# One-hot rows of the first router moved from GpSimd to VectorE, and the first loads of FFN2 reordered over two DMA queues

### Which function is being tuned?

```python
def _L0_ffn_ref(token_inputs, Wg, W1, W2):            # 8 experts, D 1024, H 4096
    logits = einsum('bnd,de->bne', token_inputs, Wg)
    expert_idx = argmax(softmax(logits))
    mask = one_hot(expert_idx, 8)
    pos = cumsum(mask, axis=1) * mask - mask          # place of a token in its expert
    keep = mask * (pos < capacity)                    # capacity = N // 8
    dispatch = keep[..., None] * one_hot(pos, capacity)
    expert_inputs = einsum('bnd,bnec->becd', token_inputs, dispatch)
    h = gelu(einsum('becd,edh->bech', expert_inputs, W1))
    expert_outputs = einsum('bech,ehd->becd', h, W2)
    return einsum('becd,bnec->bnd', expert_outputs, combine)

x = x + 0.5 * _L0_ffn_ref(_layernorm(x), Wg, W1, W2)
x = x + _L0_attn_ref(_layernorm(x), ...)   # in-projection, silu, h = a*h + u scan, gate, out-projection, + its input
x = x + 0.5 * _L0_ffn_ref(_layernorm(x), Wg, W1, W2)
```

### What was edited?

Three parts. In the router, the four GpSimd instructions that make `RK` for a chunk become one VectorE instruction of 128x512, with a semaphore `s_rkd` of its own; GpSimd keeps `VHI` and `VLO`. ScalarE's queue issues W1 blocks 0 to 5 of FFN2's first step at the head of the last turn of the recurrence, once the last in-projection is done. SyncE's queue issues blocks 6 and 7, then waits for the scatters and issues the first two row tiles, and only then the eight W2 blocks.

```diff
--- before.py
+++ after.py
@@ -242,6 +242,7 @@
         s_slot = sem("s_slot")
         s_jq = sem("s_jq")
         s_rk = sem("s_rk")
+        s_rkd = sem("s_rkd")
         s_ls = sem("s_ls")
         s_idr = sem("s_idr")
         s_xg = [sem(f"s_xg{i}") for i in range(4)]
@@ -447,7 +448,6 @@
 
             def v1_load(j, hb):
                 if j == 0:
-                    sp.wait_ge(s_p, 16 * NCH)
                     sp.wait_ge(s_yy, 32)
                 else:
                     sp.wait_ge(s_h5, (j - 1) * 32 + 4 * (hb + 1))
@@ -467,13 +467,13 @@
                 sp.dma_start(out=W2[hb][:], in_=w2b[(j * 8 + hb) * 128:(j * 8 + hb + 1) * 128, :]
                              ).then_inc(s_c2[hb], 16)
 
-            for hb in range(8):
-                v1_load(0, hb)
-            for hb in range(8):
-                v2_load(0, hb)
+            v1_load(0, 6)
+            v1_load(0, 7)
             sp.wait_ge(s_sc2, 16 * 16)
             xr_load(0)
             xr_load(1)
+            for hb in range(8):
+                v2_load(0, hb)
             for j in range(T2):
                 if j + 1 < E:
                     xr_load(2 * j + 2)
@@ -521,8 +521,6 @@
                     g.wait_ge(s_ls, c - 1)
                 for t in range(4):
                     o = t * 128
-                    g.tensor_scalar(RK[b][:, o:o + 128], IOTA, JJ[b][:, t:t + 1], None,
-                                    ALU.is_equal).then_inc(s_rk, 1)
                     g.tensor_scalar(VHI[b][:, o:o + 128], IOTC, COL[b][:, t:t + 1],
                                     HI[:, 4 * c + t:4 * c + t + 1], ALU.is_equal, ALU.mult
                                     ).then_inc(s_rk, 1)
@@ -729,7 +727,8 @@
                 if c >= 3:
                     p = c - 3
                     b = p % 2
-                    t.wait_ge(s_rk, 12 * (p + 1))
+                    t.wait_ge(s_rkd, p + 1)
+                    t.wait_ge(s_rk, 8 * (p + 1))
                     for tt in range(4):
                         o = tt * 128
                         t.matmul(PLT, RK[b][:, o:o + 128], VHI[b][:, o:o + 128],
@@ -1035,6 +1034,13 @@
             for c in range(NCH + 1):
                 prev = c - 1
                 ow = 4 * (prev - OWN)
+                if c == NCH:
+                    s.wait_ge(s_p, 16 * NCH)
+                    s.wait_ge(s_pg, 1)
+                    for hb in range(6):
+                        s.wait_ge(s_c1[hb], 16 * E)
+                        s.dma_start(out=W1[hb][:], in_=w1b[hb * 128:(hb + 1) * 128, :]
+                                    ).then_inc(s_c1[hb], 16)
                 for ft in range(8):
                     if c < NCH:
                         r = c * 16 + ft
@@ -1214,11 +1220,17 @@
                     fin(v.tensor_reduce(SEG[:], s16(T64[:]), AX.X, ALU.add))
                     fence()
                     if p >= 2:
-                        v.wait_ge(s_rk, 12 * (p - 1))
+                        v.wait_ge(s_rk, 8 * (p - 1))
                     fin(v.scalar_tensor_tensor(JJ[p % 2][:], SEG[:], -128.0, pc, ALU.mult, ALU.add))
                     v.scalar_tensor_tensor(COL[p % 2][:], IDA[:, p * 4:p * 4 + 4], 16.0, SEG[:],
                                            ALU.mult, ALU.add).then_inc(s_jq, 1)
                     fence()
+                    if p >= 2:
+                        v.wait_ge(s_ls, p - 1)
+                    v.tensor_tensor(RK[p % 2][:].rearrange("p (t s) -> p t s", s=128),
+                                    IOTA.unsqueeze(1).broadcast_to([128, 4, 128]),
+                                    JJ[p % 2][:].unsqueeze(2).broadcast_to([128, 4, 128]),
+                                    ALU.is_equal).then_inc(s_rkd, 1)
                 if c < NCH:
                     ic = IDA[:, c * 4:c * 4 + 4]
                     pick(e3(Lc), MX1[:, c * 4:c * 4 + 4], cst("MOFF")[:, c:c + 1], ic)
```

### What did one profiled run look like?

How to read it: one execution, slowest core, us unless ns; L and a number is a source line. 1 busy time by engine, 2 the same in 40 slices (tenths; PEclk the granted TensorE clock), 3 DMA queues, 4 the chain that set the end, 5 groups by cost and what they waited for, 6 DMA issues and landing times.

```text
span 6301.2 us, 87121 instructions; the slowest of 8 cores (6263.5 to 6301.2 us)
## 1 busy us (share of the span) xinstructions
PE 5839.9 (93%) x31275; PEld 2898.3 (46%) x31800; DVE 1845.1 (29%) x4888; ACT 1578.6 (25%) x2504; POOL 847.8 (13%) x968
## 2 busy tenths in 40 slices
PE   6579999999999999998999999899999985899996
PEld 3334444444444444444444444444444432566664
DVE  3323113123122122122111111477777775000001
ACT  0012222122221222211212212244444431222221
POOL 7910000000000000000000000011111122000332
PEclk7689999999999999999999999999999997899998
DMA  9856755745745736736625642522222334899987
GB/s 270 207 110 192 134 108 183 129 129 161 136 136 146 142 121 149 132 127 154 124 84 125 120 111 84 137 91 90 83 90 83 104 129 142 294 315 316 303 303 256
DMA packets 202019, 984.22 MB, mean 156 GB/s; under 512 B 23804, under 2 KB 23932, under 8 KB 135776
## 3 DMA queue, kind: packets, MB, share of 16 engines
q0 software_dynamic: 68832, 402.76, 29.5%
q1 hardware_dynamic: 114336, 441.63, 22.1%
q10 hardware_dynamic: 18432, 134.23, 5.5%
HBM read 946.99 MB, written 239.08 MB: 188 GB/s over the span
## 4 chain that ended last, share of the span: by engine, by line
PE 72%; DVE 12%; issue 6%; POOL 4%; DMA 4%; DVEq 1%; SPq 1%; ACT 0%; POOLq 0%; another core or an unknown queue 0%; ACTq 0%
PE PH L773 27%; PE PY L794 27%; PE PH L942 7%; PE PY L964 7%; PE PH L811 3%; DVE XNB L1329 2%; DVE BN L1250 1%; POOL VLO L529 1%; POOL VHI L526 1%; DVE BN L1251 1%; POOL RK L524 1%; DVE YS L1523 1%; DMA XS<-win 1%; DMA y1d<-YO 1%; PE PY L835 1%
## 5 line engine op out<-in xcount | busy, mean ns | idle before, releaser
L794 PE MATMUL PY<-W,H 128*128 128x512 bf16 x8011 | 1768.0, 379 | 33.8 <-DVE YO L1414 24.6
L773 PE MATMUL PH<-XGT,W 128*128 128x512 bf16 x8026 | 1769.5, 380 | 24.8 <-ACT H L1002 14.3
L773 PEld LDWEIGHTS PH<-XGT,W 128*128 128x128 bf16 x8192 | 802.4, 98 | 986.6 <-issue 23.8
L794 PEld LDWEIGHTS PY<-W,H 128*128 128x128 bf16 x8192 | 798.2, 98 | 980.3 <-issue 29.3
L811 PE MATMUL PH<-XGT,WINT 128*128 128x512 bf16 x3969 | 957.4, 381 | 10.8 <-DVE YO L1414 2.0
L1002 ACT ACTIVATE H<-PH 128x512 bf16<-128x512 f32 x1024 | 611.1, 597 | 1140.0 <-PE PH L773 1137.8
L811 PEld LDWEIGHTS PH<-XGT,WINT 128*128 128x128 bf16 x4096 | 382.4, 99 | 455.3 <-issue 53.0
L1414 DVE CAST YO<-PY 128x1024 bf16<-128x1024 f32 x64 | 78.3, 1224 | 1573.7 <-PE PY L794 1573.4
L1021 ACT ACTIVATE YO<-PY 128x1024 bf16<-128x1024 f32 x64 | 65.5, 1023 | 1703.4 <-PE PY L794 1607.5
L539 POOL DMA_INDIRECT XG<-xp,IDALL x128 | 128.3, 1002 | 2550.1 <-DVE XNB L1268 2526.7
L942 PE MATMUL PH<-XGT,W 128*128 128x256 bf16 x3840 | 428.8, 274 | 12.7 <-ACT H L1087 9.4
(11 more groups left out here) (238 smaller groups left out, 3400.0 us busy)
## 6 DMA issues: line engine op xcount, KB each, us to landing
W<-w POOLq DMA_DIRECT2D x128, 1024.0 KB, 16.0
XT<-xt SPq DMA_DIRECT2D x128, 512.0 KB, 8.4
XS<-xp SPq DMA_DIRECT2D x128, 512.0 KB, 6.5
w1b<-W ACTq DMA_DIRECT2D x64, 1024.0 KB, 7.1
w2b<-W ACTq DMA_DIRECT2D x64, 1024.0 KB, 6.6
XG<-xp SPq DMA_DIRECT2D x128, 512.0 KB
W<-w1b SPq DMA_DIRECT2D x64, 1024.0 KB, 9.6
W<-w2b SPq DMA_DIRECT2D x64, 1024.0 KB, 7.0
```

Source lines behind the costliest of these rows:

```text
L773: mm = t.matmul(PH[n % 2][:], w[:, dc * 512 + hh:dc * 512 + hh + 128], xg[:, dc * 512:(dc + 1) * 512], start=(dc == 0), stop=(dc == 7))
L794: mm = t.matmul(PY[i][:, sub * 512:(sub + 1) * 512], H1[:, hc * 512 + st * 128:hc * 512 + st * 128 + 128], w[:, o:o + 512], start=(hc == 0 ...
```

### What were the times without the change?

| what | value |
|---|---|
| time, three runs | 6506.85 us median, 6297.38 to 6918.24 |
| the profiled execution's own time | 6302.73 us |
| its span (slowest core; all cores 6263.5 to 6301.2) | 6301.2 us |
| mean granted TensorE clock, all cores | 0.964 to 0.967 |
| busy: PE, DVE, ACT, POOL | 5839.9, 1845.1, 1578.6, 847.8 us |
| chain that ended last: PE, DVE, issue, POOL, DMA | 72%, 12%, 6%, 4%, 4% |
| 40 to 60 us: DMA share, GB/s | 1.00, 329 |
| 120 to 160 us: DMA share, GB/s, PE clock | 0.86, 246, 0.71 |
| 5340 to 5360 and 5360 to 5380 us: PE busy, GB/s | 0.00 and 0.00 us, 327 and 344 |
| L1523, VectorE, 128x512 with a PSUM operand | 687 ns |
| waits of PE for POOL (L735 for VLO L529), 100 to 280 us | 62.2 us, 21 times |

### Did it help?

Faster: a run takes 1.3% less time than it did.

The ratio of after to before is 0.9865, with a 95% interval of 0.9846 to 0.9883: the kernel is 1.35% faster, about 85 us. The five runs of after took 6205.56, 6206.97, 6629.96, 6833.31 and 6942.14 us; their median, 6629.96 us, lies above the range of the prediction, and above the median of before too. Before has five runs by now, 6297.38, 6427.23, 6506.85, 6581.37 and 6918.24 us, with the same median of 6506.85 us as the first three.

What follows compares the result with a forecast made beforehand. The prediction took two short stages to bind where the change acts: the router, paced by GpSimd, and the gap before FFN2, where TensorE waits for rows. 6302 - 40 - 35 = 6227 us, range 6180 to 6295.

Steps and rivals of the forecast that it cites:

- the base of the sum: Whole kernel: the sum starts from 6302 us, and the rest of the kernel, over 5,900 us, stays.
- The two terms: Whole kernel: 40 us saved in the router and 35 us at FFN2's start, both subtracted from 6302 us.
- The router: Router, paced by GpSimd: the period of 8.54 us falls by about 1.3 us over some 31 chunks, 40 us.
- a loop over two chunks: Router: one chunk in (8.2 + 6.35) / 2 = 7.3 us, so the full 2.4 us isn't won.
- The two terms of the loop: Router: 8.2 us from one-hot products to COL of the chunk two later, then 6.35 us of GpSimd work.
- The input: Router: 2.1 MB of logits input per chunk at 329 GB/s needs 6.4 us and doesn't bind.
- The gap before FFN2: FFN2's start: first rows, loaded ahead of W2, land near 5347 us, 36 us earlier; 35 us counted.
- The feared other side: Router and X1R loads: VectorE and GpSimd slow each other, early W1 blocks delay X1R; 6320 us, no separate chance given.

### Why the forecast of the change held and the stated time did not

**The main cause.** The kernel is 1.35% faster because two waits shrank. Moving the `RK` rows from GpSimd, which paced the router, to VectorE brought the end of the router forward by 38.9 us (321.2 to 282.3 us, mean of the cores), and putting the first row tiles of FFN2 ahead of the W2 blocks, with six W1 blocks loaded earlier, cut the gap before FFN2 by 39.4 us (55.0 to 15.6 us). Each part alone gave its own share: with only the VectorE instruction the mean span fell by 41.8 us, with only the new order of loads by 37.5 us, together by 81.5 us.

**The step that failed: the base of the sum.** The prediction took 40 and 35 us from 6302 us, the time of the one profiled execution, held that the rest of the kernel, over 5,900 us, stays as it was there, and gave 6227 us with a range of 6180 to 6295. The median of the five runs after the change was 6629.96 us. The two terms are not what missed: as a ratio the forecast is 6227 / 6302 = 0.988, beside a measured 0.9865 (0.9846 to 0.9883), and the two shortest runs, 6205.56 and 6206.97 us, lie inside the range. The base is what missed. The three times known of the kernel before went from 6297.38 to 6918.24 us with a median of 6506.85, so the sum started 204 us below that median, and its range of 115 us had no room for a scatter of 621 us. After the change the scatter was as wide: three of the five runs took 6630 to 6942 us. Even from the median the sum would have given 6507 - 75 = 6432 us, 198 us below the measured one. The forecast of the change held, the stated absolute time did not.

**The router: 40 us forecast, 38.9 measured.** The prediction said that not all of the 2.4 us a chunk would be won, because a loop over two chunks (one-hot products, logits and ranks on TensorE, slot math on VectorE, tiles on GpSimd) would allow one chunk in 7.3 us. Measured were 7.4 to 7.5 us between 80 and 240 us. The two terms of the loop were each a little short. The way from the products to the slot math took 8.8 us in the turn read and not 8.2; TensorE's transposes of the logits took 1.88 us there, at a granted clock of 0.50, and 1.27 us, at 0.82, in the turn that the forecast had read. GpSimd's work was 6.65 us and not 6.35, because its first `VHI` stretches to 1.22 us beside VectorE's wide instruction. The Trainium skill, GPSIMD Engine Reference, section Specifications, says that GpSimd's way to SBUF is shared with VectorE and contended by VectorE instructions with two SBUF inputs. `RK` has two, and the trace agrees with 1.22 against 0.79 us. In the middle of the router a chunk gained 1.0 to 1.1 us, less than the 1.3 forecast, which makes 31 to 34 of the 38.9 us; the rest came at its two ends and was not taken apart, so that the total came within 1.1 us of the forecast is in part luck. That the loop was the limit was tested by moving the one-hot products one chunk later in TensorE's order: between 80 and 200 us GpSimd's idle time fell from 16.4 us to nothing, and a chunk took 6.6 us instead of 7.6 on the same core.

**The input, one step further.** The prediction held the input stream (6.4 us a chunk at 329 GB/s) to be no limit, and at 7.4 us a chunk it was none: TensorE showed no wait for it between 80 and 240 us. With the one-hot products one chunk later, GpSimd's own work (6.65 us) was the limit, with the input just behind it. The router still ended only 7 us earlier and not 17 to 22, because the loads of one chunk took 43.6 us. In 10 us in the middle of them GpSimd's queue, with its W1 blocks, had 78% of the DMA engines' time; that these blocks are the cause is what the trace suggests, as no run issued them later.

**The gap before FFN2: 35 us forecast, 39.4 measured.** The sign and the cause were right, the size was 4 us short. The forecast let the rows land 14 us behind the last slot math; on core 0, which it had read, they landed 12.9 us behind it, and that core's gap fell by 37.9 us (54.4 to 16.5). That the W2 blocks behind the rows would come in time held: from the first matmul of FFN2 to the end the cores took 901.9 us, and 903.5 before. The prediction told the gain as the rows' load getting ahead of the weight blocks, and the chain before shows just that, SyncE's queue busy with the issues of W2 blocks (L467) until it reaches the rows at 5354 us:

```profile
5341.32 6.72 SPq L467
...
5351.03 2.92 SPq L467
```

What it left out is the scatter that must finish before the rows can be loaded, and that the same blocks slow. Before the change it was not the last wait, and after it it costs 2.7 us; with only half of the reordering it costs far more. With the rows first but all W1 blocks issued late, the scatter took 12.3 us instead of 2.7 and the load 8.9 instead of 4.6, and the gap was 28.7 us; with the W1 blocks early but the rows behind the W2 blocks the scatter took 10.3 us and the load 14.7, and the gap was 37.2 us; both together gave 15.6. The Trainium skill, DMA: Bandwidth & Descriptors, section Issuing engines are not separate DMA queues, says that transfers issued by ScalarE, SyncE and GpSimd share 16 DMA engines and interleave there; these times agree, since GpSimd's scatter slowed beside SyncE's blocks. What ScalarE's queue bought was an earlier time of issue, on engines that had been a third busy.

**The feared other side.** It was to be 6320 us: VectorE's wide instruction and GpSimd's would slow each other, and the early W1 blocks would delay the loads of the last residual rows (`X1R`). Both effects exist. The stretched `VHI` costs 0.43 us a chunk, about 0.2 us (an estimate) of the period of a two-chunk loop. One `X1R` load took 20.3 us beside the early blocks, but the stretch it stands in went from 63.4 to 63.6 us.

### What carries over to other kernels?

When work is taken from the pacing engine of a pipeline, look for the loop that runs through the other engines, count over how many chunks it closes, and expect (rest of the loop + new work) / chunks; here that gave 7.3 us for a measured 7.4 to 7.5, where the engine's own work would have said 6.35. With the loop made a chunk longer, a chunk took 6.6 us. A small transfer that gates a stage should be issued ahead of bulk blocks, and so should what must finish before it: the scatter took 8 to 10 us longer where only half of the reordering was made. Where the times before already scatter by 10%, the effect should be stated as a ratio, and an absolute time needs a range as wide as that scatter.

### What did the runs show of the hardware?

VectorE's 128x512 instruction with two SBUF inputs took 0.69 us, and the GpSimd instruction started inside it 1.22 instead of 0.79 us. The last scatter of normalized rows took 2.7 to 3.0 us from issue to landing once six of the eight W1 blocks were loaded early and the rows stood ahead of W2, 10.3 us beside W2 blocks and 12.3 us beside W1 blocks. With loads that cast float32 to bf16 among them the engines showed 206 GB/s at the same share of 1.0 at which plain loads showed 329 to 332, but the profile counts the bytes that such a load writes; by the bytes read it was about 340 GB/s. A low figure of GB/s beside casting loads is therefore no sign of room left. TensorE's eight transposes of the logits took 1.27 us at a granted clock of 0.82 and 1.88 us at 0.50.
